# Graph attention with a folded key product on 8 cores: three of the four slices of the weights' product split in the head, moved around the transposes and the queries, and the head's loads made wider

## The chip, the cores and the metric

One Trainium2 chip, eight cores, one program on all of them. Each core computes 512 of the 4096 rows. The metric is the device time of the slowest core in microseconds (us), taken as the median of several executions. Engines are written as the profile writes them: PE (matrix engine), PEld (its weight loads), DVE (vector), ACT (scalar), POOL, SP (the engine that only issues DMAs here).

## The reference, cut to what matters

```
h   = relu(layernorm(x))                      # x: 4096 x 512
q   = h @ Wq.T + bq
k   = key @ Wk.T + bk
v   = value @ Wv.T + bv
s   = (q @ k.T) / 64 * adj                    # 4096 x 4096
s   = where(|s| < 1e-5, -1e9, s)
out = x + (softmax(s) @ v) @ Wm.T + bm
```

## The kernel before, in words

Two products are folded so that neither k nor v is ever formed. The queries are multiplied by Wk first, so the scores are (q Wk) key^T plus a constant for each row; and M = Wm Wv is formed once (`m_product`), so that the output is (P value) M plus a bias. Everything on a core is fp32, but most matmuls are done in three fp32r passes over a high and a low part of each operand (`three`: high x high, high x low, low x high). For that each operand is split: ACT copies it to fp32r (the "hi" part), DVE subtracts this from the original (the "lo" part), in this order, by `weight_to_hi` / `weight_to_lo` for weights and `piece_to_hi` / `piece_to_lo` for the streamed keys and values.

The head, up to the first scores, is what the change touches. Each engine runs its own list in program order and waits on semaphores:

- SP issues all loads, in the order in which they are to arrive: slice 0 of Wm and Wv (two transfers named opening and one named opening_rest), rows 0 to 127 of x, slice 1 of Wm and Wv, the other three row blocks of x, then slices 2 and 3 of Wm and Wv, the four slices of Wq and of Wk (each 128 x 512, 256 KB), and then the keys (`raw<-stream`) and adjacency (`rows<-adj_chunks`).
- PE: `m_product(0)`, (1), (2), the three of them on unsplit fp32; the 16 transposes of the normed x (L281); `m_product(3)` in three passes (L243, solo<-parts); the query product (L243, duo<-hq,parts, 48 matmuls); the product with Wk (L243, solo<-turned,parts, 48 matmuls); then the scores.
- DVE: the statistics of each block of x (L552, L553), the reciprocal root (L556 to L564), half of the normed blocks (L567), the low parts of Wm 3, Wv 3 and Wq 0 (L540), the low part of h (L577), and so on down to the low parts of the queries (L592) and the constants of the rows (L594, L596).
- ACT: a copy of ones (L453), the square root of the variance (L456) with its bias from POOL, the other half of the normed blocks (L459), the high parts of the weights (L403), of h (L468), of M (L473), of the queries (L481).

M occupies banks 4 to 7 until both of its parts have been taken; the product with Wk writes the same banks (the wait on `m_lo` in its first slice). The queries use banks 0 to 3, which the transposes used before.

After the head come 16 pairs of score blocks and then 16 pairs of value blocks on PE, each with work on ACT and DVE beside them, and the final product with M. None of that is changed.

Of the kernel before, what the change touches and what calls it, by code (L numbers as in the profile page):

```python
# [12 lines left out]
P = 128  # L13
# [14 lines left out]
UNSPLIT = 3  # L28
OPENING = 768
# [7 lines left out]
WEIGHT_SPLITS = [(i, k) for k in range(UNSPLIT, KC) for i in (WM, WV)] + [(i, k) for i in (WQ, WK) for k in range(KC)]  # L37
# [13 lines left out]
def build(nc, x, opening, opening_rest, weights, stream, adj_chunks, vecs_in, bm, out):  # L51
    with ExitStack() as ctx:
# [33 lines left out]
        head_in = [[sem(f"head_in{i}_{k}") for k in range(KC)] for i in range(4)]  # L86
        opening_in = [sem(f"opening_in{n}") for n in range(3)]
        x_in = [sem(f"x_in{t}") for t in range(T)]
# [4 lines left out]
        ident_zero, ident_ready, ones_ready, eps_ready, pool_set = (  # L93
            sem(s) for s in ("ident_zero", "ident_ready", "ones_ready", "eps_ready", "pool_set"))
# [4 lines left out]
        m_ready, m_hi, m_lo = sem("m_ready"), sem("m_hi"), sem("m_lo")  # L99
# [24 lines left out]

        def raw_weight(i, k):


            return scores[:, PAIRS + (2 * k + i if i in (WM, WV) else 4 * i + k), :]


        first_slices = scores[:, PAIRS:PAIRS + 2, :].rearrange("p a b -> p (a b)")
        first_wm = first_slices[:, 0:OPENING].rearrange("p (h c) -> p h c", h=2)[:, :, 0:D // 2]

        def first_wv(d):
            at = d * OPENING // 2 + D // 2 if d < 2 else OPENING + (d - 2) * P
            return first_slices[:, at:at + P]
# [41 lines left out]
        with nc.Block() as block:  # L178

            @block.sync  # L180
            def _(sp):
                def load_weight(i, k):
                    sp.dma_start(raw_weight(i, k), weights[bass.ts(KC * i + k, P), :]).then_inc(head_in[i][k], 16)  # L183

                def load_x(t):
                    sp.dma_start(rows[:, 0, t, :], x[bass.ts(t, P), :]).then_inc(x_in[t], 16)  # L186
# [26 lines left out]
                for k in range(2, KC):  # L213
                    load_weight(WM, k)
                    load_weight(WV, k)
                for i in (WQ, WK):
                    for k in range(KC):
                        load_weight(i, k)
# [14 lines left out]
                sp.dma_start(rows[:, 0, :, :], x.rearrange("(t p) d -> p t d", p=P)).then_inc(x_again, 16)  # L233
# [6 lines left out]
            def _(pe):  # L240
# [6 lines left out]
                def m_product(k):  # L247
                    for d in range(KC):
                        cut = slice(d * P, (d + 1) * P)
                        if k == 0:  # L250
                            if d != 1:
                                pe.wait_ge(opening_in[min(d, 2)], 16)
# [5 lines left out]
                        elif k < UNSPLIT:  # L258
                            if d == 0:
                                pe.wait_ge(head_in[WM][k], 16)  # L260
                                pe.wait_ge(head_in[WV][k], 16)
                            nc.tensor.matmul(bank(4 + d), raw_weight(WV, k)[:, cut], raw_weight(WM, k), start=False, stop=False)
# [21 lines left out]
                m_product(KC - 1)  # L284

                for k in range(KC):
# [3 lines left out]
                    for o in range(KC):  # L290
# [4 lines left out]
                        if k == KC - 1:  # L295
                            last.then_inc(q_ready, 1)

# [102 lines left out]
            def _(act):  # L400
                def weight_to_hi(i, k):
                    act.wait_ge(head_in[i][k], 16)
# [58 lines left out]
                for k in range(UNSPLIT, KC):  # L461
                    weight_to_hi(WM, k)
                    weight_to_hi(WV, k)
# [13 lines left out]
                piece_to_hi(1)  # L477
                act.wait_ge(vecs_here, 16)
                for o in range(KC):
                    act.wait_ge(q_ready, o + 1)  # L480
                    nc.scalar.activation(turned[:, o, 0, :], bank(o), ACT.Identity, bias=vecs[:, 0, o:o + 1]).then_inc(q_hi, 1)  # L481
                piece_to_hi(2)
# [48 lines left out]
            def _(dve):  # L531
# [37 lines left out]
                for k in range(UNSPLIT, KC):  # L569
                    weight_to_lo(WM, k)  # L570
                    weight_to_lo(WV, k)
# [9 lines left out]
                for d in range(KC):  # L581
                    dve.wait_ge(m_hi, d + 1)
                    less_hi(m_parts[:, d, 1, :], m_lo, bank(4 + d), m_parts[:, d, 0, :])
# [6 lines left out]
                for o in range(KC):  # L590
                    dve.wait_ge(q_hi, o + 1)
                    nc.vector.scalar_tensor_tensor(out=turned[:, o, 1, :], in0=bank(o), scalar=vecs[:, 0, o:o + 1],  # L592
                                                   in1=turned[:, o, 0, :].bitcast(F32), op0=ALU.add, op1=ALU.subtract).then_inc(q_lo, 1)
                link(nc.vector.tensor_scalar(row_bc[:, :], bank(0), vecs[:, 1, 0:1], bq_bk[:, :], ALU.mult, ALU.add))  # L594
# [217 lines left out]
            def _(pool):  # L812
                nc.gpsimd.memset(ones[:, :], 1.0).then_inc(ones_ready, 1)
# [4 lines left out]
                nc.gpsimd.memset(eps_bias[:, :], EPS).then_inc(eps_ready, 1)  # L818
# [34 lines left out]
```

## Time and profile before

| | |
|---|---|
| median of 3 runs | 238.82 us (238.47 to 238.96) |
| the profiled execution | 238.33 us; span of its slowest core (core 7) 236.6 us |
| spans of the eight cores | 235.6 to 236.6 us, granted TensorE clock 1.00 on all |
| PE busy | 228.8 us, 97% of the span |
| DVE busy | 193.0 us, 82% |
| ACT busy | 137.4 us, 58% |
| chain that ended last | PE 84%, DVE 5%, DMA 3%, ACT 2%, issue 2% |
| DMA | 32.95 MB, 139 GB/s over the span |

The span runs from the first to the last instruction of a core, and the device time holds 1.7 us more around it. PE is busy nearly always, so the chain of waits is mostly PE; the part of it that is not PE lies in the first 19 us, between 174 and 190 us, and at the very end. A busy share of PE says that an instruction was in flight on it, not that it worked at full rate.

### The profile page before, as it was taken

Reading aid. Unit: us, or ns where it says so; the run is one execution under the profiler, and the core shown is the slowest. Engines: PE = TensorE matmul, PEld = TensorE weight load, DVE = VectorE, ACT = ScalarE, POOL = GpSimd, SP = SyncE. Lnnn points to the kernel's source line nnn. Section 1 sums busy time; section 2 is a strip of 40 time slices with the busy share of each in tenths; the row PEclk is TensorE's granted clock in tenths of the full one; section 3 lists DMA queues with packets and bytes.
Section 4 is the critical chain, followed back from the end, with each engine's and each line's share of the span. In section 5 each row is a group of like instructions: output and inputs, shape, how many; then the busy total and the mean of one; then the engine's idle time right before and its main releaser. Section 6 shows DMA issues by size and latency. Waiting matters only on the chain.

```text
span 236.6 us, 2732 instructions; the slowest of 8 cores (235.6 to 236.6 us)
## 1 busy us (share of the span) xinstructions
PE 228.8 (97%) x1008; PEld 185.9 (79%) x1008; DVE 193.0 (82%) x208; ACT 137.4 (58%) x153; POOL 1.8 (1%) x10
## 2 busy tenths in 40 slices
PE   4998999999999999999999999999999999999994
PEld 3656887888888888888888888888888878888884
DVE  0449979665989888889886969999997999997952
ACT  2069765628767777667699979757219854001300
POOL 3000000000000000000000000000000000000000
PEclk9999999999999999999999999999999999999999
DMA  5999992265756657493740222224322630000022
GB/s 148 304 310 322 221 320 108 90 155 150 226 152 208 183 175 226 137 265 98 241 166 22 91 90 89 89 91 152 116 93 86 163 106 0 0 0 0 3 89 89
DMA packets 10333, 32.95 MB, mean 139 GB/s; under 512 B 1232, under 2 KB 1872, under 8 KB 9296
## 3 DMA queue, kind: packets, MB, share of 16 engines
q1 hardware_dynamic: 10320, 32.78, 45.3%
q8 instruction: 8, 0.13, 0.2%
q14 instruction: 5, 0.04, 0.1%
HBM read 31.73 MB, written 1.05 MB: 139 GB/s over the span
## 4 chain that ended last, share of the span: by engine, by line
PE 84%; DVE 5%; DMA 3%; ACT 2%; issue 2%; SPq 1%; DVEq 0%; ACTq 0%
PE duo L243 53%; PE solo L243 30%; DMA rows<-x 3%; DVE parts L540 2%; DVE scores L658 2%; ACT rows L459 1%; SPq L186 1%; ACT L456 1%; DVE hq L540 1%; ACT hq L450 0%; DVE sums L673 0%; PE duo L306 0%; SPq L183 0%; DVE solo L684 0%; SPq L205 0%
## 5 line engine op out<-in xcount | busy, mean ns | idle before, releaser
L243 PE MATMUL duo<-hq,parts 128*128 128x512 f32 x480 | 112.3, 390 | 0.0
L243 PEld LDWEIGHTS duo<-hq,parts 128*128 128x128 f32 x480 | 90.0, 188 | 18.6
L243 PE MATMUL solo<-turned,parts 128*128 128x512 f32 x192 | 46.8, 392 | 0.0
L243 PEld LDWEIGHTS solo<-turned,parts 128*128 128x128 f32 x192 | 36.0, 188 | 8.1 <-issue 0.7
L540 DVE TENSOR_TENSOR parts<-raw,parts 128x1024 fp32r<-128x1024 f32 x32 | 38.9, 1217 | 0.0
L243 PE MATMUL solo<-hq,parts 128*128 128x512 f32 x144 | 35.6, 392 | 0.3 <-DVE solo L684 0.3
L423 ACT ACTIVATE parts<-raw 128x1024 fp32r<-128x1024 f32 x32 | 33.4, 1049 | 0.9 <-DMA raw<-stream 0.9
L243 PEld LDWEIGHTS solo<-hq,parts 128*128 128x128 f32 x144 | 26.8, 188 | 6.2 <-DVE solo L684 0.7
L624 DVE TENSOR_TENSOR scores<-duo,rows 128x1024 f32<-128x1024 f32 x16 | 19.6, 1224 | 11.6 <-PE duo L243 11.4
L428 ACT ACTIVATE duo<-row_bc 128x1024 f32<-128x1024 f32 x16 | 16.4, 1027 | 21.6 <-DVE scores L624 21.6
L440 ACT ACTIVATE scores<-scores 128x1024 f32<-128x1024 f32 x16 | 16.9, 1056 | 13.3 <-DVE scores L658 13.2
L639 DVE TENSOR_TENSOR lowest<-lowest,scores 128x1024 f32<-128x1024 f32 x16 | 19.5, 1221 | 0.3
L673 DVE TENSOR_TENSOR sums<-sums,scores 128x1024 f32<-128x1024 f32 x14 | 17.1, 1222 | 0.9
L630 DVE SCALAR_TENSOR_TENSOR scores<-scores 128x1024 f32<-128x1024 f32 x13 | 15.8, 1216 | 0.0
L436 ACT ACTIVATE scores<-scores,steep_bias 128x1024 f32<-128x1024 f32 x13 | 15.0, 1154 | 0.4
L434 ACT ACTIVATE scores<-scores 128x1024 f32<-128x1024 f32 x13 | 13.6, 1046 | 0.0
L243 PE MATMUL duo<-turned,parts 128*128 128x512 f32 x48 | 13.3, 389 | 0.0
L540 DVE TENSOR_TENSOR hq<-scores,hq 128x1024 fp32r<-128x1024 f32 x8 | 9.7, 1218 | 3.4 <-ACT hq L450 3.4
L658 DVE TENSOR_TENSOR scores<-scores,solo 128x1024 f32<-128x1024 f32 x10 | 12.1, 1213 | 0.2 <-PE solo L334 0.2
L528 ACT ACTIVATE turned<-solo 128x512 fp32r<-128x512 f32 x3 | 1.8, 599 | 18.1 <-PE solo L243 18.1
L540 DVE TENSOR_TENSOR turned<-scores,turned 128x1024 fp32r<-128x1024 f32 x8 | 9.7, 1218 | 1.9 <-ACT turned L450 1.9
L243 PEld LDWEIGHTS duo<-turned,parts 128*128 128x128 f32 x48 | 9.0, 188 | 1.9
(98 smaller groups left out, 167.8 us busy)
## 6 DMA issues: line engine op xcount, KB each, us to landing
raw<-stream SPq DMA_DIRECT2D x32, 512.0 KB, 3.7
rows<-adj_chunks SPq DMA_DIRECT2D x8, 1024.0 KB, 6.8
scores<-weights SPq DMA_DIRECT2D x14, 256.0 KB, 8.1
rows<-x SPq DMA_DIRECT2D x4, 256.0 KB, 6.7
rows<-x SPq DMA_DIRECT2D x1, 1024.0 KB, 8.2
out<-rows SPq DMA_DIRECT2D x3, 256.0 KB, 2.1
scores<-opening SPq DMA_DIRECT2D x2, 192.0 KB, 2.6
out_bias<-bm SPq DMA_DIRECT2D x1, 256.0 KB, 15.0
```

What stands on the lines that cost most here:

```text
L243: last = nc.tensor.matmul(to, w(a), m(b), start=start and n == 0, stop=stop and n == len(PARTS) - 1, skip_group_check=seeds)
L423: nc.scalar.activation(piece_part(s, 0), raw[:, s % RAW, :], ACT.Copy).then_inc(piece_hi, 1)
L428: nc.scalar.activation(duo[g % 2][:, :, :], both(row_bc[:, :]), ACT.Copy).then_inc(seeded, 1)
L434: nc.scalar.activation(steep_of(g), pair_of(g), ACT.Abs).then_inc(abs_done, 1)
L436: nc.scalar.activation(steep_of(g), steep_of(g), ACT.Relu, bias=steep_bias[:, :], scale=-STEEP).then_inc(steep, 1)
L440: nc.scalar.activation(pair_of(g), pair_of(g), ACT.Exp, scale=-1.0 / SCORE_DIV).then_inc(exped, 1)
L540: nc.vector.tensor_tensor(to, x, dt_hi.bitcast(F32), ALU.subtract).then_inc(lo_sem, 1)
L624: nc.vector.tensor_tensor(pair_of(g), duo[g % 2][:, :, :], rows[:, c % 2, 2 * (g % 2):2 * (g % 2) + 2, :], ALU.mult).then_inc(scored, 1)
L630: nc.vector.scalar_tensor_tensor(out=pair_of(g), in0=steep_of(g), scalar=PENALTY, in1=pair_of(g), op0=ALU.min, op1=ALU.subtract).then_inc( ...
L639: nc.vector.tensor_tensor(lowest[:, :, :], lowest[:, :, :], pair_of(g), ALU.min).then_inc(low_done, 1)
L658: nc.vector.tensor_tensor(pair_of(g), pair_of(g), both(bank(4 if first else 1)), ALU.subtract).then_inc(shifted, 1)
L673: nc.vector.tensor_tensor(sums[:, :, :], pair_of(0) if g == 1 else sums[:, :, :], pair_of(g), ALU.add).then_inc(summed, 1)
```

## The change

Only slice 0 of the weights' product M stays unsplit; slices 1, 2 and 3 are split and done in three passes. `m_product(1)` stays ahead of the transposes, `m_product(2)` comes behind them, and `m_product(3)` moves behind the query product. The splits of slice 1 are put, on DVE, between the statistics of the first and the second half of x, and on ACT ahead of the square root. The parts of M are taken behind those of the queries. The loads are laid out so that two slices or two row blocks come in one transfer of 512 KB: opening (192 KB), the rest of slice 0 (320 KB), slice 1 of Wm and Wv, x in two halves, slice 2, Wq in two, slice 3, Wk in two. The first instruction of ACT is now a square root of the small bias, with the memset it needs put first on POOL.

```diff
-UNSPLIT = 3
-OPENING = 768
+OPENING = 384
+HEAD = 2 * KC
...
-WEIGHT_SPLITS = [(i, k) for k in range(UNSPLIT, KC) for i in (WM, WV)] + [(i, k) for i in (WQ, WK) for k in range(KC)]
+WEIGHT_SPLITS = [(i, k) for k in (1, 2) for i in (WM, WV)] + [(WQ, k) for k in range(KC)]
+WEIGHT_SPLITS += [(i, 3) for i in (WM, WV)] + [(WK, k) for k in range(KC)]
...
+        def head_piece(i, k):
+            return k if i in (WM, WV) else KC + 2 * (i - WQ) + k // 2
+        def home_of(n):
+            return scores[:, PAIRS + 2 * n:PAIRS + 2 * n + 2, :].rearrange("p a b -> p (a b)")
...
-            slot, at = (0, i) if i in (WM, WV) else ((1 if i == WQ else 3) + k // 2, k % 2)
+            slot, at = ((3 if k == 1 else 0), i) if i in (WM, WV) else ((1 if i == WQ else 3) + k // 2, k % 2)
...
-                for n in range(2):
-                    sp.dma_start(first_slices[:, n * OPENING // 2:(n + 1) * OPENING // 2],
-                                 opening[bass.ts(n, P), :]).then_inc(opening_in[n], 16)
-                sp.dma_start(first_slices[:, OPENING:2 * D], opening_rest).then_inc(opening_in[2], 16)
-                load_x(0)
-                load_weight(WM, 1)
-                load_weight(WV, 1)
-                for t in range(1, T):
-                    load_x(t)
...
+                sp.dma_start(home_of(0)[:, 0:OPENING], opening).then_inc(opening_in, 16)
+                sp.dma_start(home_of(0)[:, OPENING:2 * D], opening_rest).then_inc(head_in[0], 16)
+                load_weights(1)
+                for n in range(T // 2):
+                    sp.dma_start(rows[:, 0, 2 * n:2 * n + 2, :].rearrange("p t d -> p (t d)"),
+                                 x[bass.ts(n, P), :]).then_inc(x_in[n], 16)
+                load_weights(2)
+                load_weights(head_piece(WQ, 0))
...
                                 if d == 0 and h == 1:
-                                    pe.wait_ge(opening_in[1], 16)
+                                    pe.wait_ge(head_in[0], 16)
...
-                for k in range(KC - 1):
-                    m_product(k)
+                m_product(0)
+                m_product(1)
                 pe.wait_ge(ident_ready, 1)
...
-                m_product(KC - 1)
+                m_product(2)
...
+                m_product(3)
+
                 for k in range(KC):
                     weight_ready(pe, WK, k)
...
+                    if i == WK and k < 2:
+                        act.wait_ge(m_used, 1)
+                    elif i in (WM, WV) and k == KC - 1:
+                        act.wait_ge(m_used, 2)
...
+                act.wait_ge(eps_ready, 1)
+                nc.scalar.activation(std[:, 0:1], eps_bias[:, :], ACT.Sqrt).then_inc(root_there, 1)
                 act.wait_ge(ones_ready, 1)
                 nc.scalar.activation(ones_hi[:, :], ones[:, :], ACT.Copy).then_inc(ones_split, 1)
-                act.wait_ge(eps_ready, 1)
+                weight_to_hi(WM, 1)
+                weight_to_hi(WV, 1)
+                act.wait_ge(root_there, 1)
                 act.wait_ge(var_ready, T)
...
-                for d in range(KC):
-                    act.wait_ge(m_ready, d + 1)
-                    nc.scalar.activation(m_parts[:, d, 0, :], bank(4 + d), ACT.Copy).then_inc(m_hi, 1)
+                weight_to_hi(WM, 3)
+                weight_to_hi(WV, 3)
...
                     nc.scalar.activation(turned[:, o, 0, :], bank(o), ACT.Identity, bias=vecs[:, 0, o:o + 1]).then_inc(q_hi, 1)
+                for d in range(KC):
+                    act.wait_ge(m_ready, d + 1)
+                    nc.scalar.activation(m_parts[:, d, 0, :], bank(4 + d), ACT.Copy).then_inc(m_hi, 1)
...
                 for t in range(T):
-                    dve.wait_ge(x_in[t], 16)
+                    dve.wait_ge(x_in[t // 2], 16)
                     link(nc.vector.bn_stats(bn[:, t, :], rows[:, 0, t, :]))
                     nc.vector.bn_aggr(mean_var[:, t, :], bn[:, t, :]).then_inc(var_ready, 1)
+                    if t == 1:
+                        weight_to_lo(WM, 1)
+                        weight_to_lo(WV, 1)
```

PE, from the start of the program. In the rows of before, the x16 of L281 are the transposes, the x12 behind them is `m_product(3)`, the x48 is the query product, and the rows solo<-turned are the product with Wk:

```order
L256 MATMUL solo<-scores 128x256 x8
L262 MATMUL solo<-scores 128x512 x8
L281 MATMUL duo<-ident,rows 128x128 x16
L243 MATMUL solo<-parts 128x512 x12
L243 MATMUL duo<-hq,parts 128x512 x48
L243 MATMUL solo<-turned,parts 128x512 x24
```

and in the changed kernel:

```order
L260 MATMUL solo<-scores 128x256 x8
L246 MATMUL solo<-parts 128x512 x12
L282 MATMUL duo<-ident,rows 128x128 x16
L246 MATMUL solo<-parts 128x512 x12
L246 MATMUL duo<-hq,parts 128x512 x48
L246 MATMUL solo<-parts 128x512 x12
L246 MATMUL solo<-turned,parts 128x512 x24
```

Two unsplit slices ahead of the transposes have become one split slice, and a third group of 12 stands between the queries and the product with Wk.

DVE, from the start of the program to the normed blocks, before (each BN_STATS with its BN_AGGR is one block of x; L556 is the reciprocal that follows ACT's square root):

```order
L552 BN_STATS bn<-rows 128x6
L553 BN_AGGR mean_var<-bn 128x2
L552 BN_STATS bn<-rows 128x6
L553 BN_AGGR mean_var<-bn 128x2
L552 BN_STATS bn<-rows 128x6
L553 BN_AGGR mean_var<-bn 128x2
L552 BN_STATS bn<-rows 128x6
L553 BN_AGGR mean_var<-bn 128x2
L556 RECIPROCAL rstd<-std 128x4
```

and in the changed kernel:

```order
L567 BN_STATS bn<-rows 128x6
L568 BN_AGGR mean_var<-bn 128x2
L567 BN_STATS bn<-rows 128x6
L568 BN_AGGR mean_var<-bn 128x2
L555 TENSOR_TENSOR parts<-scores,parts 128x512 x2
L567 BN_STATS bn<-rows 128x6
L568 BN_AGGR mean_var<-bn 128x2
L567 BN_STATS bn<-rows 128x6
L568 BN_AGGR mean_var<-bn 128x2
L574 RECIPROCAL rstd<-std 128x4
```

The low parts of slice 1 now stand in the middle of the statistics.

ACT, the first instructions, before:

```order
L453 ACT_TABLE_LOAD
L453 ACTIVATE ones_hi<-ones 128x128
L456 ACT_TABLE_LOAD
L456 ACTIVATE std<-mean_var,eps_bias 128x4
L459 ACTIVATE rows<-rows,newton,rstd 128x512 x2
L403 ACTIVATE parts<-scores 128x512 x4
```

and in the changed kernel:

```order
L463 ACT_TABLE_LOAD
L463 ACTIVATE std<-eps_bias 128x1
L465 ACTIVATE ones_hi<-ones 128x128
L412 ACTIVATE parts<-scores 128x512 x2
L470 ACTIVATE std<-mean_var,eps_bias 128x4
L473 ACTIVATE rows<-rows,newton,rstd 128x512 x2
L412 ACTIVATE parts<-scores 128x512 x4
```

One table load instead of two stands in the head, and the two high parts of slice 1 come ahead of the square root.

## Rows read from the trace of the kernel before

**Rows 1.** Chain of waits to 34 us: start us, us, what was waited for.

```profile
4.46 7.59 DMA rows<-x
...
13.07 1.28 ACT L456
...
14.36 0.31 ACT std L456
...
15.70 1.52 ACT rows L459 x2
...
17.77 1.30 DVE parts L540 x2
...
19.21 3.01 PE solo L243 x12
22.22 10.88 PE duo L243 x48
33.10 1.00 PE solo L243 x4
```

**Rows 2.** Windows: PE, PEld, DVE, ACT, POOL busy (x count), clock, DMA share, GB/s.

```profile
33.10:172.00 138.90, 138.90 (x617) 114.68 (x617) 120.34 (x114) 99.57 (x102) 0.00 (x0) 1.00 0.47 147
172.00:190.00 18.00, 17.72 (x80) 14.32 (x79) 16.67 (x18) 12.36 (x14) 0.00 (x0) 1.00 0.41 116
190.00:221.00 31.00, 31.00 (x138) 25.63 (x138) 29.07 (x28) 6.94 (x9) 0.00 (x0) 1.00 0.05 18
```

**Rows 3.** Timeline of PE: start us, us, instruction, count, idle before it and releaser.

```profile
3.48 5.86 PE L256 MATMUL solo<-scores 128*128 128x256 f32 x16 [3.48 <-DMA scores<-opening]
9.18 7.40 PE L262 MATMUL solo<-scores 128*128 128x512 f32 x16
16.42 1.91 PE L281 MATMUL duo<-ident,rows 128*128 128x128 f32 x16
```

**Rows 4.** Timeline of DVE: statistics, and the pace of weight splits.

```profile
7.14 0.69 DVE L552 BATCH_NORM_STATS2 bn<-rows 128x6 f32<-128x512 f32 x1 [7.14 <-DMA rows<-x]
...
10.15 0.69 DVE L552 BATCH_NORM_STATS2 bn<-rows 128x6 f32<-128x512 f32 x1 [2.10 <-DMA rows<-x]
...
11.67 0.18 DVE L553 BATCH_NORM_AGGREGATE mean_var<-bn 128x2 f32<-128x6 f32 x1
...
12.80 0.18 DVE L553 BATCH_NORM_AGGREGATE mean_var<-bn 128x2 f32<-128x6 f32 x1
...
22.81 1.28 DVE L540 TENSOR_TENSOR parts<-scores,parts 128x512 fp32r<-128x512 f32 x2
```

**Rows 5.** Timeline of the issues on SP's queue.

```profile
2.10 0.43 SPq L186 DMA_DIRECT2D rows<-x  x1
...
3.52 1.38 SPq L186 DMA_DIRECT2D rows<-x  x3
```

**Rows 6.** L207 (opening_rest, 128 KB): time from issue to landing.

```profile
DMA to landing us min/median/max: 3.7/3.7/3.7
```

**Rows 7.** Windows of the head, columns as in rows 2.

```profile
4.50:9.00 4.50, 4.50 (x15) 3.65 (x13) 0.88 (x2) 0.00 (x0) 0.00 (x0) 1.00 0.90 277
17.00:18.00 1.00, 1.00 (x12) 1.00 (x11) 0.23 (x1) 1.00 (x3) 0.00 (x0) 1.00 1.05 375
```

**Rows 8.** PE's weight loads of L256, 3 to 7.7 us, then 8.1 to 9.1 us.

```profile
L256 PEld LDWEIGHTS solo<-scores 128*128 128x128 f32 x11 | 3.5, 334 | 4.3 <-DMA scores<-opening 3.5
...
L256 PEld LDWEIGHTS solo<-scores 128*128 128x128 f32 x4 | 0.8, 190 | 0.1
```

**Rows 9.** Timeline of ACT and DVE: parts of M, of the queries, row constants.

```profile
22.16 2.06 ACT L473 ACTIVATE m_parts<-solo 128x512 fp32r<-128x512 f32 x4
...
24.02 2.47 DVE L540 TENSOR_TENSOR m_parts<-solo,m_parts 128x512 fp32r<-128x512 f32 x4
...
31.16 2.67 ACT L481 ACTIVATE turned<-duo,vecs 128x512 fp32r<-128x512 f32 x4 [2.96 <-PE duo L243]
31.88 2.73 DVE L592 SCALAR_TENSOR_TENSOR turned<-duo,vecs,turned 128x512 fp32r<-128x512 f32 x4 [1.64 <-ACT turned L481]
```

More of the change, by code:

```diff
@@ L84, in build @@
         solo = [ctx.enter_context(nc.psum_tensor(f"solo{i}", [P, 512], F32)) for i in range(4)]
-        head_in = [[sem(f"head_in{i}_{k}") for k in range(KC)] for i in range(4)]
-        opening_in = [sem(f"opening_in{n}") for n in range(3)]
-        x_in = [sem(f"x_in{t}") for t in range(T)]
+        head_in = [sem(f"head_in{n}") for n in range(HEAD)]
+        opening_in = sem("opening_in")
+        x_in = [sem(f"x_in{n}") for n in range(T // 2)]
         raw_in = [sem(f"raw_in{s}") for s in range(RAW)]
@@ L98, in build @@
         h_turned, h_hi, h_lo = sem("h_turned"), sem("h_hi"), sem("h_lo")
-        m_ready, m_hi, m_lo = sem("m_ready"), sem("m_hi"), sem("m_lo")
+        m_used, m_ready, m_hi, m_lo = sem("m_used"), sem("m_ready"), sem("m_hi"), sem("m_lo")
         q_ready, q_hi, q_lo = sem("q_ready"), sem("q_hi"), sem("q_lo")
@@ L181, in _, with load_weights @@
             def _(sp):
[L182 to L186, printed above, removed]
+                def load_weights(n):
+                    sp.dma_start(home_of(n), weights[bass.ts(n - 1, P), :]).then_inc(head_in[n], 16)
                 def load_piece(s):
@@ L232, in _ @@
                 sp.wait_ge(masked, PAIRS)
-                sp.dma_start(rows[:, 0, :, :], x.rearrange("(t p) d -> p t d", p=P)).then_inc(x_again, 16)
+                sp.dma_start(rows[:, 0, :, :].rearrange("p (n t) d -> p n (t d)", n=T // 2),
+                             x.rearrange("(n p) c -> p n c", p=P)).then_inc(x_again, 16)
                 for n, (t, cut) in enumerate(STORES):
@@ L270, in m_product @@
                                 last.then_inc(m_ready, 1)
-                for k in range(KC - 1):
-                    m_product(k)
+                            elif d == KC - 1:
+                                last.then_inc(m_used, 1)
+                m_product(0)
+                m_product(1)
                 pe.wait_ge(ident_ready, 1)
@@ L460, in _ @@
                                          scale=rstd[:, t:t + 1]).then_inc(normed_too, 1)
-                for k in range(UNSPLIT, KC):
-                    weight_to_hi(WM, k)
-                    weight_to_hi(WV, k)
+                weight_to_hi(WM, 2)
+                weight_to_hi(WV, 2)
                 weight_to_hi(WQ, 0)
@@ L568, in _ @@
                                             ALU.subtract, ALU.mult).then_inc(normed, 1)
-                for k in range(UNSPLIT, KC):
-                    weight_to_lo(WM, k)
-                    weight_to_lo(WV, k)
+                weight_to_lo(WM, 2)
+                weight_to_lo(WV, 2)
                 weight_to_lo(WQ, 0)
@@ L580, in _ @@
                 weight_to_lo(WQ, 3)
-                for d in range(KC):
-                    dve.wait_ge(m_hi, d + 1)
-                    less_hi(m_parts[:, d, 1, :], m_lo, bank(4 + d), m_parts[:, d, 0, :])
+                weight_to_lo(WM, 3)
+                weight_to_lo(WV, 3)
                 for k in range(KC):
@@ L593, in _ @@
                                                    in1=turned[:, o, 0, :].bitcast(F32), op0=ALU.add, op1=ALU.subtract).then_inc(q_lo, 1)
+                for d in range(KC):
+                    dve.wait_ge(m_hi, d + 1)
+                    less_hi(m_parts[:, d, 1, :], m_lo, bank(4 + d), m_parts[:, d, 0, :])
                 link(nc.vector.tensor_scalar(row_bc[:, :], bank(0), vecs[:, 1, 0:1], bq_bk[:, :], ALU.mult, ALU.add))
@@ L812, in _ @@
             def _(pool):
+                nc.gpsimd.memset(eps_bias[:, :], EPS).then_inc(eps_ready, 1)
                 nc.gpsimd.memset(ones[:, :], 1.0).then_inc(ones_ready, 1)
@@ L833 @@
     stream = np.concatenate([keys, values], axis=0)
-    weights = np.concatenate([np.asarray(L0_gnn_Wm).T, np.asarray(L0_gnn_Wv), np.asarray(L0_gnn_Wq).T, np.asarray(L0_gnn_Wk)], axis=0)
+    slices = lambda a: np.asarray(a).reshape(-1, P, D)
+    beside = lambda blocks: np.concatenate([np.concatenate(two, axis=1) for two in zip(blocks[0::2], blocks[1::2])], axis=0)
+    wm, wv = slices(np.asarray(L0_gnn_Wm).T), slices(L0_gnn_Wv)
+    weights = beside([s for k in range(1, KC) for s in (wm[k], wv[k])] + list(slices(np.asarray(L0_gnn_Wq).T)) + list(slices(L0_gnn_Wk)))
     vecs = np.stack([np.asarray(v).reshape(KC, P).T for v in (L0_gnn_bq, L0_gnn_bk, L0_gnn_bv)], axis=1).reshape(P, 3 * KC)
-    wm, wv = weights[0:P], weights[D:D + P]
-    opening = np.concatenate([np.concatenate([wm[:, 0:D // 2], wv[:, 0:P]], axis=1),
-                              np.concatenate([wm[:, D // 2:], wv[:, P:2 * P]], axis=1)], axis=0)
+    opening = np.concatenate([wm[0][:, 0:D // 2], wv[0][:, 0:P]], axis=1)
+    opening_rest = np.concatenate([wm[0][:, D // 2:], wv[0][:, P:]], axis=1)
     x, adj = np.asarray(x), np.asarray(adj)
@@ L843 @@
         chunks = adj[mine].reshape(ROWS, C, SUBS, P).transpose(1, 3, 2, 0).reshape(C * P, SUBS * ROWS)
-        arrays = {"x": x[mine], "opening": opening, "opening_rest": wv[:, 2 * P:], "weights": weights, "stream": stream, "adj_chunks": chunks, "vecs_in": vecs,
+        arrays = {"x": beside(slices(x[mine])), "opening": opening, "opening_rest": opening_rest, "weights": weights, "stream": stream, "adj_chunks": chunks, "vecs_in": vecs,
                   "bm": np.asarray(L0_gnn_bm)}
```

38 lines of the change are left out of this document (15 added, 23 removed).

## The prediction, made before the changed kernel ran

> **What bounds the kernel now.** I read the chain of waits first. It starts with the landing of the last block of x at 12.05 us, goes through its statistics, 1.28 us of ACT's table load, the square root, the normed blocks, and the splits of slice 3 on ACT and then DVE, and reaches PE at 19.21 us with `m_product(3)`; from there the queries follow at 22.22 and the product with Wk at 33.10, all PE [rows 1]. So there are two regimes. Up to 19.21 us the end is set by x: PE waits for the results of a chain through DMA, DVE and ACT. From 19.21 us PE itself sets it. The windows say how firmly: from 33.1 to 172 us PE is busy for 138.90 of 138.90 us, from 172 to 190 for 17.72 of 18.00, from 190 to 221 for all of it [rows 2]. Two rules follow. What is taken off PE ahead of 19.21 us is worth nothing unless the x chain gets shorter too, and what is added to PE behind it costs its full length, since there is only 0.28 us of idle time up to 221 us in which a delay could vanish.
>
> The timeline of PE shows what lies ahead of the transposes now: slice 0 from 3.48 to about 9.2 us, slices 1 and 2 unsplit from 9.18 to 16.58, and the transposes at 16.42 [rows 3]. Unsplit slices are slow (below), but these stand in time in which PE has nothing else to do.
>
> **The change, part by part.** I number the places by what PE does: M1, M2, M3 are the slices of the product, T the transposes, Q the queries, K the product with Wk.
>
> *PE's work.* A pass of 128 x 512 takes 10.88 / 48 = 0.227 us [rows 1], so a split slice of 12 is 2.72 us. An unsplit slice takes at most 7.40 / 2 = 3.70 us [rows 3]. Ahead of T two unsplit slices (7.40) become one split one (2.72). Between T and Q a split slice stays what it was. Between Q and K a slice of 2.72 us is new. The total is up to 7.40 + 2.72 - 3 x 2.72 = 1.96 us shorter, but by place it is -4.68 us where PE waits for x and +2.72 us where PE is the bound.
>
> *When can T and Q begin.* This hangs on the x chain, so I work that out on core 7. In bytes on the one queue, the second block of x now has 1.57 MB issued up to its end (slice 0, first block, slice 1 of both, itself), and it landed at 10.15 us, as its statistics start then after a wait [rows 4]. In the changed kernel the first half of x, two blocks in one transfer, ends at the same 1.57 MB (slice 0, slice 1, two blocks). I take the same landing, 10.15. The second half ends at 2.10 MB like the last block now, thus at 12.05.
>
> DVE then has, in order: two blocks of statistics, 11.67 + 0.18 - 10.15 = 1.70 us [rows 4]; two low parts of slice 1, 1.28 us [rows 4]; two more blocks of statistics, 1.70 us. That is 10.15 + 4.68 = 14.83, and the second half of x has landed 1 us before DVE comes to it. Now the statistics end at 12.80 + 0.18 = 12.98 [rows 4]. So this part is 1.85 us later: the two splits, and the first block's statistics, which today run at 7.14 in an idle gap [rows 4] and are now delayed to 10.15 by sharing a transfer.
>
> Against it the table load goes. It stands at 13.07 on the chain for 1.28 us [rows 1]; with the square root as ACT's first function the load falls in the opening, in the place of the one that is there. ACT's root starts 0.09 us behind the statistics, at 14.92 instead of 14.36. Net: the x chain is 0.56 us longer. What is late next is unchanged in form (root, reciprocal, normed blocks, four splits on ACT, low parts on DVE), so PE gets the low part of slice 2 at 19.21 + 0.56 = 19.77.
>
> *Is PE there in time.* M0 may lose a little: its second half-column now waits for one transfer of 320 KB. opening_rest, which ends at the same 0.52 MB today, was issued at 1.64 and needed 3.7 us [rows 6], so it may be 5.3 before PE goes on, where it had started at 3.48. That is up to 1 us, M0 ends by about 10.2 to 11.3, and it costs nothing because M1 has to wait for the low part of Wv at 13.13. M1 runs 13.2 to 15.9, T about 17 to 18.9 (1.91 us [rows 3], the last normed block at 17.8), both ahead of 19.77. Cover for M1 is about 3 us.
>
> *From there on.* M2 19.77 to 22.8, Q to 33.10 + 0.56 = 33.66, M3 2.72 us, K starts at 36.38 instead of 33.10: **+3.28 us**.
>
> *The new wait in K.* Its first slice needs M's parts out of banks 4 to 7. ACT takes the queries' high parts first (31.16 + 2.67 now, 34.4 after), then M's at 0.52 us each, no faster than M3 delivers them every 0.68; DVE has the queries' low parts until 34.61 + 0.56 = 35.2 and then M's at 0.62 each [rows 9]: 35.8, 36.4, 37.0, 37.7. K's four blocks want them at 36.4, 37.1, 37.7, 38.4. Cover 0.6 us; I cost the wait at nothing, with 0 and +0.7 as its bounds. Behind DVE's four instructions stand the row constants for K's third slice, 2.5 us later in a stage that is itself 3.3 later, so that is no loss.
>
> *Splits.* Four more high and four more low parts. Those of slice 2 take the place of slice 3's; those of slice 3 take the place of M's parts during Q. Nothing.
>
> *Loads.* 14 transfers of weights and 4 of x are 11 in all with slice 0. An issue takes 0.43 to 0.46 us and the last x is issued at 4.4 [rows 5], 7.6 before it lands [rows 1], so SP's issuing isn't the limit. What wider rows do to the flow this trace can't show alone: from 4.5 to 9 us the queue moved 277 GB/s, the best microsecond of the head had 375 [rows 7]. Bounds: at 277 nothing changes (0). If everything behind the opening (0.20 MB at 3.48) flowed at 375 GB/s, 1.38 MB would take 3.7 us, x's first half would land at 7.15 and the chain would be 3.0 us shorter: +0.28 in total. Upward, a transfer counts as landed only when its slowest sixteenth is, so half a microsecond (+0.5). I take 0, since the same bytes stand ahead of the same block and the better rate was reached with rows of the old width too.
>
> The Trainium skill, DMA: Bandwidth & Descriptors, section "Anatomy of one DMA", puts a transfer at about 2.0 us plus its bytes at 436 GB/s. By it 1.57 MB issued from 0.74 would be there at 6.35 us as an estimate, and the sum would come out at -0.5 us. The trace disagrees: 0.79 MB, which the same reckoning puts at 4.5 us, landed at 7.14 [rows 4].
>
> The sum is +3.28 on a profiled execution of 238.33 us (span 236.6): 241.6. That execution lies 0.49 under the median of 238.82, so I predict 238.82 + 3.28 = **242.1 us**, a ratio of 1.014.
>
> **The rivals.**
>
> *A. Faster: x lands early, and the shorter work of PE counts.* The point from which it decides: the root must start 2.72 us earlier than now, at 11.64, so x's first half must be there by 11.64 - 0.09 - 4.68 = 6.87 us. Beyond that PE takes over, and the change is worth at most 1.96 us of PE's work and the 1.28 us load, 235.6 us. Landing at 6.35 gives 238.3, the time that the skill's estimate leads to. For it: the table load is really on the chain. Against it: 0.79 MB landed at 7.14, and twice that would have to land sooner. 5 in 100.
>
> *B. Slower, but by less.* Wider transfers raise the rate, first half of x between 7.2 and 9.4 us: 239.1 to 241.3. The rise of the rate from 277 to 375 in the head speaks for it; that both were had with narrow rows speaks against. Its lower end touches no change. 15 in 100.
>
> *C. Slower by more: PE comes late or at half pace.* Its first 11 loads of L256 take 334 ns each and the four behind 8.1 us take 190, at a column for the clock that reads 1.00 [rows 8]: PE starts slow after idling and nearly doubles its pace later. The changed kernel has a pause in front of M1, from about 10.5 to 13.2 us. Should M1 run at half pace throughout, it is 5.44 us, T ends at 20.5, and M2 begins 0.8 later than in the forecast: 242.9. With M0's pause, the wait in K (+0.7) and a late x (+0.5) added, 244. 20 in 100.
>
> The Trainium skill, TensorE: Matmul & The Clock Gate, section "Why this matters for your kernels", warns that a long pause between bursts of matmuls sends the clock from 2.4 back to 1.2 GHz. Once PE has begun, this trace has no pause of its own beyond 1 us up to 172 us, so it can't be weighed here; by it rival C is real but most of the price is hidden ahead of 19.77.
>
> *D. The change doesn't do what it says.* The table of functions loaded for the root could fail to serve the copies behind it. ACT's list has one load where two were, so I leave this out.
>
> **How the numbers follow.** Forecast 60 in 100, its own range 241.4 to 242.8 (x's first half between 9.5 and 10.8 us). The range to hold 8 in 10: down to 240.3, which takes in more than half of B, and up to 243.8, nearly all of C. A measurement of this kernel tells 0.2% (0.5 us) from no change. Faster is A, 0.05; same is the low end of B, 0.03; slower is the rest, 0.92.
>
> **What would show it.** Right: the square root starts at 14.9, with no table load in front of it, behind statistics that come one after another from about 10.2 us with two splits inside; PE idles between M0 and about 13.2 us; the M2 group starts at 19.8 and the K group at 36.4, with M3 between; everything behind it shifted by 3.3 us, and PE's busy time down while the span is up. Wrong: x's first half landing before 9 us (B), before 6.9 (A); PE passes of 0.45 us in M1 or M2, or a wait on m_lo in K (C); or a gap that closes again between 36 us and the end, which would break the reading of rows 2.

## The result, and the profile after

The changed kernel takes 241.86 us (241.37 to 242.91, 5 runs) against 238.82: a ratio of 1.0134, 95% interval 1.011 to 1.0158, thus 3.0 us slower. The forecast was 242.1. In some executions of several of these kernels, the kernel before among them, the granted clock sat at 0.81 on some cores for most of the span; all ratios leave those executions out. The profiled execution took 241.69 us. Its page and the spans by core:

```profile
span 239.9 us, 2752 instructions; the slowest of 8 cores (238.5 to 239.9 us)
...
PE 230.1 (96%) x1016; PEld 189.3 (79%) x1016; DVE 195.4 (81%) x212; ACT 138.8 (58%) x157; POOL 1.8 (1%) x10
```

```profile
core 0: 238.5 us, clock 1.000
...
core 2: 239.9 us, clock 0.986
...
core 4: 239.8 us, clock 0.993
```

Before, all eight cores stood at clock 1.00 and within 1 us of each other. Now five of them show less than 1.000, and the slowest is core 2. The chain of waits of core 2 (start us, us, what), which answers to [rows 1]:

```profile
2.10 7.92 DMA rows<-x
...
10.04 0.71 DVE bn L567
...
11.75 1.19 DVE parts L555 x2
...
13.07 5.46 PE solo L246 x12
18.53 1.90 PE duo L282 x16
20.43 2.77 PE solo L246 x12
23.20 10.88 PE duo L246 x48
34.08 7.93 PE solo L246 x35
```

The table load and the square root are gone from it, and the two low parts of slice 1 and slice 1 itself are on it: the x12 at 13.07, which takes 5.46 us, where the x12 at 20.43 takes 2.77. The last row is slice 3 and the first of Wk's product in one. The timeline of the same core (start us, us, engine, line, operation):

```profile
10.04 0.69 DVE L567 BATCH_NORM_STATS2 bn<-rows 128x6 f32<-128x512 f32 x1 [10.04 <-DMA rows<-x]
...
11.66 1.26 DVE L555 TENSOR_TENSOR parts<-scores,parts 128x512 fp32r<-128x512 f32 x2
...
13.07 5.46 PE L246 MATMUL solo<-parts 128*128 128x512 f32 x12 [3.25 <-DVE parts L555]
...
14.64 0.30 ACT L470 ACTIVATE std<-mean_var,eps_bias 128x4 f32<-128x4 f32 x1 [5.64 <-DVE mean_var L568]
...
20.19 3.01 PE L246 MATMUL solo<-parts 128*128 128x512 f32 x12
...
33.91 2.88 PE L246 MATMUL solo<-parts 128*128 128x512 f32 x12
...
36.63 5.60 PE L246 MATMUL solo<-turned,parts 128*128 128x512 f32 x24
```

Windows of core 2 (PE, PEld, DVE, ACT, POOL busy, then granted clock, DMA share, GB/s):

```profile
12.00:13.00 1.00, 0.00 (x0) 0.00 (x0) 1.00 (x3) 0.00 (x0) 0.00 (x0) 0.50 1.03 332
...
14.00:18.00 4.00, 4.00 (x11) 3.06 (x10) 2.25 (x9) 2.33 (x5) 0.00 (x0) 0.50 0.98 315
18.00:19.00 1.00, 1.00 (x7) 0.80 (x6) 0.96 (x2) 1.00 (x4) 0.00 (x0) 0.64 0.98 324
19.00:20.00 1.00, 1.00 (x12) 1.00 (x10) 0.93 (x2) 0.57 (x2) 0.00 (x0) 1.00 0.90 236
```

```profile
36.60:176.00 139.40, 139.40 (x620) 115.03 (x619) 120.78 (x114) 100.31 (x103) 0.00 (x0) 1.00 0.43 138
```

From 36.6 us to 176 PE is busy without a gap, as it was from 33.1 in [rows 2], so what is lost by then is lost. In the kernel before the product with Wk began at 32.77 on this core, 3.86 us earlier:

```profile
32.77 5.70 PE L243 MATMUL solo<-turned,parts 128*128 128x512 f32 x24
```

And core 0, PE alone:

```profile
12.44 3.01 PE L246 MATMUL solo<-parts 128*128 128x512 f32 x12 [1.99 <-DVE parts L555]
15.91 1.94 PE L282 MATMUL duo<-ident,rows 128*128 128x128 f32 x16 [0.47 <-DVE rows L585]
18.86 3.01 PE L246 MATMUL solo<-parts 128*128 128x512 f32 x12 [1.01 <-DVE parts L555]
...
32.59 2.88 PE L246 MATMUL solo<-parts 128*128 128x512 f32 x12
35.30 5.60 PE L246 MATMUL solo<-turned,parts 128*128 128x512 f32 x24
```

In the kernel before slice 3 stood here on the same core:

```profile
18.89 3.00 PE L243 MATMUL solo<-parts 128*128 128x512 f32 x12
```

Here slice 1 takes 3.01 us, and slice 2 starts at 18.86. The core loses the 2.71 us from 32.59 to 35.30 and little else: its span went from 236.0 to 238.5. That is partly luck of this execution, since x's first half landed at 9.41 us on this core, 0.76 earlier than the second block before, and so paid for a longer chain behind it.

### The profile page after: what moved, and what is told of

The parts are those of the page before. It is cut to its first block, busy times and chain, and to the rows that moved or that the text cites. A ratio compares the mean times of both kernels' runs of the same rounds, so it can differ in the third digit from the quotient of the medians.

```text
span 239.9 us, 2752 instructions; the slowest of 8 cores (238.5 to 239.9 us)
## 1 busy us (share of the span) xinstructions
PE 230.1 (96%) x1016; PEld 189.3 (79%) x1016; DVE 195.4 (81%) x212; ACT 138.8 (58%) x157; POOL 1.8 (1%) x10
## 4 chain that ended last, share of the span: by engine, by line
PE 87%; DVE 5%; DMA 3%; issue 2%; ACT 1%; SPq 1%; DVEq 0%; ACTq 0%
PE duo L246 52%; PE solo L246 33%; DMA rows<-x 3%; DVE parts L555 2%; DVE scores L677 2%; PE duo L282 1%; DVE bn L567 1%; DVE hq L555 0%; ACT hq L459 0%; DVE sums L692 0%; PE duo L310 0%; DVE solo L703 0%; DVE rows L827 0%; PE duo L338 0%; PE solo L332 0%
## 5 line engine op out<-in xcount | busy, mean ns | idle before, releaser
L246 PE MATMUL solo<-parts 128*128 128x512 f32 x36 | 11.3, 476 | 3.3 <-DVE parts L555 3.3
L246 PEld LDWEIGHTS solo<-parts 128*128 128x128 f32 x36 | 8.2, 234 | 5.5 <-issue 3.6
```

The costliest lines, as they stand in the source:

```text
L246: last = nc.tensor.matmul(to, w(a), m(b), start=start and n == 0, stop=stop and n == len(PARTS) - 1, skip_group_check=seeds)
```

## The experiments

Times compare with the kernel before on the same chip. "Landing" is the moment at which DVE starts the first statistics that waited for a part of x, and "root" is ACT's square root of the variance. The mean over the cores is that of the eight cores of the profiled execution, where nothing else is said.

**1. The slice behind the queries.** The changed kernel without slice 3's product, so that M holds three of its four slices (cut; the signals of slice 3 are moved to slice 2, and two waits of ACT are changed with them):

```diff
-                m_product(3)
```

> The changed kernel without the slice 3 product behind the queries (12 matmuls left out, so M is summed over three slices; the splits of slice 3 are still made). Theory (behind 19 us what stands on PE costs its full length): 2.72 us less than the changed kernel, 239.1 us, and the product with Wk starts where the query product ends. Rival (part of slice 3 hides a wait of the product with Wk for M's or the queries' parts): the gain is under 2 us, 239.9 us or more.

Measured: 242.86 us, ratio 1.0177 (1.0163 to 1.019). Nothing was gained; it is even slower than the changed kernel. PE on its slowest core (core 1):

```profile
22.81 11.04 PE L246 MATMUL duo<-hq,parts 128*128 128x512 f32 x48
36.11 7.32 PE L246 MATMUL solo<-turned,parts 128*128 128x512 f32 x24 [2.25 <-DVE m_parts L554]
```

The query product is over at about 33.8, and the product with Wk waits until 36.1 for the low part of M, which DVE makes only behind the queries' parts. PE stood idle for 2.25 to 2.26 us at this place on all eight cores. On three of them, core 1 among them, the product then runs slowly, 7.3 us for 24 matmuls where the changed kernel needs 5.60, at a granted clock of 0.50. On the other five it takes 5.7, for instance on core 4:

```profile
36.12 5.72 PE L246 MATMUL solo<-turned,parts 128*128 128x512 f32 x24 [2.25 <-DVE m_parts L554]
```

So the rival was right about this run: the new place of M's parts is a second cost of nearly the size of slice 3, and slice 3 lies on top of it. That the time is even above the changed kernel's goes with the cores at half pace: they had the three longest spans, 240.3 to 241.1 us, the five others 238.6 to 239.5.

**2. The same with M's parts back in their old place**, during the query product, on ACT and DVE.

> The kernel of the run without the slice 3 product, with M's parts taken ahead of Wk's splits, during the query product, as in the kernel before, instead of behind the queries' parts (M is summed over three slices). That run had gained nothing, since the product with Wk waited 2.3 to 2.7 us for M's parts. Theory (slice 3 costs its 2.72 us of PE time, and the place of M's parts is a second cost that hides exactly under it): the product with Wk starts where the query product ends and the time is 2.7 us less than the changed kernel on the same chip, 239.2 us. Rival (something else holds the product with Wk, the queries' parts or Wk's splits): a wait of 2 us stays, 241 us or more.

Measured: 239.42 us, against 242.38 for the changed kernel on the same chip (below): 2.96 us less, ratio to the kernel before 1.0032 (1.0021 to 1.0044). On its slowest core (core 2):

```profile
23.92 11.04 PE L246 MATMUL duo<-hq,parts 128*128 128x512 f32 x48
34.80 5.66 PE L246 MATMUL solo<-turned,parts 128*128 128x512 f32 x24
```

No wait is left between the two. The slowest core of each execution enters the 2.96; in the mean of all cores and executions the spans differ by 2.7 us (236.8 against 239.5), which is slice 3's 2.72. Slice 3 costs its PE time, and it costs that only where nothing else fills the same place.

**3. The changed kernel again, on that chip.**

> The changed kernel itself once more, to have it on the same chip as the other three. Every theory: 1.011 to 1.016 of the kernel before, 241.4 to 242.6 us.

Measured: 242.38 us, ratio 1.0173 (1.0143 to 1.0202), above the 1.016 that was expected at most; the interval overlaps that of the first chip. On one core of the profiled execution x's first half landed at 13.49 us, and this core had the longest span, 242.6 us, where the other seven had 238.9 to 240.1. Slice 1's weights were late on it too: ACT's first high part begins at 12.25 us, on the seven others between 7.5 and 8.6. ACT, then DVE of this core:

```profile
12.25 1.15 ACT L412 ACTIVATE parts<-scores 128x512 fp32r<-128x512 f32 x2 [9.82 <-DMA scores<-weights]
...
13.49 0.69 DVE L567 BATCH_NORM_STATS2 bn<-rows 128x6 f32<-128x512 f32 x1 [13.49 <-DMA rows<-x]
```

**4. The low parts in the middle of the statistics.** The changed kernel with DVE's two low parts of slice 1 ahead of all statistics.

```diff
+                weight_to_lo(WM, 1)
+                weight_to_lo(WV, 1)
                 for t in range(T):
...
-                    if t == 1:
-                        weight_to_lo(WM, 1)
-                        weight_to_lo(WV, 1)
```

> The changed kernel with DVE's two low parts of slice 1 ahead of all statistics instead of in their middle. Slice 1's weights are there at 7.8 us, x's first half at 9.4 to 10.5, so they fit ahead of it. Theory (the two splits in the middle are on the x chain): the root starts 1.2 us earlier, at 12.8 to 13.4, slice 2 follows 4.85 us later; slice 1 follows slice 0 with no pause, so the granted clock stays at 1.00. 1.2 us for the chain and up to 0.7 for the clock: 240.0 to 240.7 us, I take 240.2. Rival (the chain is set by the landing of x's second half): gain under 0.5 us, 241.4 us.

Measured: 262.31 us. In all seven executions two or four cores, in neighbouring pairs, had a mean clock of 0.88, so the time says nothing of this step, and the expected 240.2 stays untested. None of the eleven executions of the changed kernel had such cores, though only the order of two instructions differs; why is open. The head can be read, since on the profiled execution's four such cores the clock fell to 0.81 only behind 22 us. The spans of its other four cores are 238.8, 238.6, 237.8 and 238.4 us, and on core 0:

```profile
8.45 1.29 DVE L555 TENSOR_TENSOR parts<-scores,parts 128x512 fp32r<-128x512 f32 x2 [8.45 <-ACT parts L412]
...
10.34 0.70 DVE L569 BATCH_NORM_STATS2 bn<-rows 128x6 f32<-128x512 f32 x1 [0.59 <-DMA rows<-x]
...
13.73 0.30 ACT L470 ACTIVATE std<-mean_var,eps_bias 128x4 f32<-128x4 f32 x1 [4.79 <-DVE mean_var L570]
...
15.63 3.26 PE L282 MATMUL duo<-ident,rows 128*128 128x128 f32 x16 [2.70 <-DVE rows L584]
```

From the landing of x's first half to the square root it is 3.39 us, where the changed kernel has 4.60 on every core: the two low parts had cost 1.21 us of the x chain. On the cores where x's second half came later it is up to 3.73 us, 3.49 in the mean. The kernels of experiment 8 have the low parts first too, and there the mean is 3.39 and 3.50. So the theory of the x chain holds, and not the rival, that the second half's landing sets it: the chain is 1.1 us shorter in the mean. The pause of PE isn't gone, it has moved from in front of slice 1 to in front of the transposes (0.65 to 2.70 us). On cores 0 and 5 they then run slowly, 3.26 and 3.49 us for 16 instead of 1.91, on the six others in 1.94, for instance on core 3:

```profile
15.80 1.94 PE L282 MATMUL duo<-ident,rows 128*128 128x128 f32 x16 [2.25 <-DVE rows L584]
```

**5. The table load, put back into the changed kernel.**

The edit, cut; the two waits that belong to this line go with it or move behind the copies:

```diff
-                nc.scalar.activation(std[:, 0:1], eps_bias[:, :], ACT.Sqrt).then_inc(root_there, 1)
```

> The changed kernel without its early square root: the table load stands in front of the root again. Theory (behind the change's longer statistics the x chain sets slice 2 with its whole length): root and slice 2 come 1.28 us later, the time is 1.2 us more than the changed kernel's, 243.2 us, ratio 1.018 to 1.021. Rival (the load hides, since PE comes late at half pace anyway): 242.3 us, ratio 1.015.

Measured: 242.82 us, ratio 1.0186 (1.0172 to 1.02), in the lower part of what the theory said. The changed kernel itself did not run on this chip: against its 1.0134 on one chip the ratio is 1.2 us more, against its 1.0173 on another 0.3 us, so the time alone leaves the size open. The trace shows it. The load is back in front of the root, which now stands 5.88 us behind the landing (5.98 on core 1), 1.28 more than 4.60, and the product with Wk starts 27.2 us behind the landing in the mean, where it was 26.0 in both profiles of the changed kernel:

```profile
15.61 1.28 ACT L468 ACT_TABLE_LOAD   x1 [4.71 <-DVE mean_var L566]
16.91 0.30 ACT L468 ACTIVATE std<-mean_var,eps_bias 128x4 f32<-128x4 f32 x1
```

**6. The table load, taken from the kernel before**, which changes nothing else in it.

> The kernel before with one thing of the change: the square root of the small bias as ACT's first function, so that the table load of 1.28 us leaves the x chain. Theory (two regimes): the root starts at 12.8 to 13.1 instead of 14.1 to 14.4 us, but PE's transposes still end at 18.3, because the second unsplit slice waits for its weights until 12.9; so slice 3 starts at 18.3 instead of 19.2 and the gain is 0.7 to 0.9 us: 238.0 us. Rival (the x chain alone sets the end): the whole 1.28, 237.5 us. Rival (the load was hidden anyway): 238.8 us.

Measured: 238.31 us against 238.83, ratio 0.9975 (0.9965 to 0.9985). This is the one version faster than both kernels. Its slowest core (core 2):

```profile
13.33 0.30 ACT L458 ACTIVATE std<-mean_var,eps_bias 128x4 f32<-128x4 f32 x1 [10.90 <-DVE mean_var L555]
...
14.18 3.67 PE L262 MATMUL solo<-scores 128*128 128x512 f32 x8 [0.98 <-DMA scores<-weights]
...
17.69 1.91 PE L281 MATMUL duo<-ident,rows 128*128 128x128 f32 x16
...
19.36 0.94 PE L243 MATMUL solo<-parts 128*128 128x512 f32 x3
```

Slice 3 no longer starts 4.85 us behind the root but 6.03: PE sets it, since the second unsplit slice waits until 14.18 for its weights, and the transposes run when it is done. In the mean over the cores it is 5.64 us instead of 4.85, so 0.8 of the 1.28 us off the x chain went to the next bound and 0.5 was gained, as the theory had it, though it had asked for 0.7 to 0.9.

**7. The wide loads alone, on the kernel before.**

> The kernel before with the change's loads alone (slices in pairs, x in two halves); the order on PE, ACT's table load and the splits are as before. Theory (the same bytes ahead of the same block land at the same time, and the first block's statistics lose their early place): the square root 0.5 us later, slice 3 too, 239.3 us. Rival (wider rows make the flow faster): x's halves land 0.5 us or more before the second and fourth block do now, 238.8 us or less.

The ratio is 1.0049 (1.003 to 1.0068), above the 1.003 that was expected, but this kernel had a fault of its own. On its slowest core ACT stood ready and waited for slice 3's weights, which the change loads behind Wq's:

```profile
18.54 2.19 ACT L406 ACTIVATE parts<-scores 128x512 fp32r<-128x512 f32 x4 [0.72 <-DMA scores<-weights]
```

In the changed kernel this order is harmless, as slice 3 is needed late. With it put right:

```diff
+                load_weights(3)
                 load_weights(head_piece(WQ, 0))
                 load_weights(head_piece(WQ, 2))
-                load_weights(3)
```

> The kernel before with the change's wide loads alone, slice 3's weights ahead of Wq's as before. Theory (the first block's statistics lose their early place, the flow is no faster): the square root 0.5 to 0.7 us later than in the kernel before, slice 3 starts 4.85 us behind it, 239.3 us, ratio 1.002 to 1.003. Rival (wide rows land sooner or later than the same bytes do now): the root is off this by 0.5 us or more either way, 238.8 or 239.9 us.

Measured: 239.5 us, ratio 1.0044 (1.003 to 1.0057): wide loads cost 1.0 us by themselves, somewhat more than the 0.7 that was expected. The root stands 4.7 us behind the landing of x's first half in the mean over the cores; before it stood 3.9 behind that of the second block. That is the first block's statistics, now behind a shared transfer. The landing itself, 10.3 against 10.2 us, is nearly the same.

**8. Slice 1 split early, slices 2 and 3 where they were.** The change's loads, early root and split slice 1 with the low parts first; slice 2 unsplit ahead of the transposes, slice 3 between them and the queries, M's parts in their old place.

> The change's loads, its early square root and its split slice 1 (its low parts ahead of the statistics), but slice 2 unsplit ahead of the transposes and slice 3 between them and the queries, as in the kernel before. Theory (what counts is that no slice stands behind 19 us and that the x chain has lost the table load; then slice 2's weights, landing at 13 to 14 us, set the transposes): the query product starts at about 21.2 us instead of 22, 238.2 us, like the run with the early square root alone. Rival (the split slice 1 frees PE 0.7 us sooner and this counts): 237.5 us. Rival (DVE's and ACT's added splits delay the chain): 239 us or more. Should the granted clock sit at 0.81 for the most of the span, as in the run with the low parts first, the time is near 260 us and only undisturbed cores are compared.

The ratio is 1.0102 (1.0071 to 1.0133), from two executions: slower than the theory and the first rival, and in the range of the last one, though not for its reason. It had the same late weights: on its slowest core ACT waited for them until 17.87, and slice 3, behind a pause of 1.83 us, took 4.30 instead of 3.0 us. With the load moved:

> The run with slice 1 split early, slice 2 unsplit and slice 3 between transposes and queries, with one line moved: slice 3's weights are loaded ahead of Wq's, as in the kernel before. In that run ACT had waited for them until 17.9 us on the slowest core, and slice 3 began at 19.7 to 20.6. Theory (this landing was its loss): slice 3 follows the transposes at 18.3 to 18.9 and the time is 238.1 us, 0.6 under the kernel before. Rival (the whole flow of loads is late with wide rows): ACT still waits for slice 3 until 17.3 or later, 238.8 us or more.

Measured: 238.44 us against 238.56, ratio 0.9992 (0.998 to 1.0003), no difference that can be told. Most cores did what was expected (slice 3 at 17.6 to 19.0, spans 234.7 to 236.1), but core 0 had 236.7:

```profile
5.83 6.08 PE L259 MATMUL solo<-scores 128*128 128x256 f32 x14 [1.04 <-DMA scores<-opening_rest]
11.56 3.11 PE L245 MATMUL solo<-parts 128*128 128x512 f32 x12
...
14.51 3.59 PE L264 MATMUL solo<-scores 128*128 128x512 f32 x8
...
19.61 3.01 PE L245 MATMUL solo<-parts 128*128 128x512 f32 x12
```

There the rest of slice 0, one transfer of 320 KB, was in use only from 5.83 us, so slice 0 ended late and pushed all of PE's row. The slowest of eight cores decides, and with PE as the bound the wide opening seems to count; no run with the old opening in this kernel tests it.

**9. The pause in front of slice 1 filled** with six unsplit matmuls whose results nothing uses.

```diff
                 m_product(0)
+                for _ in range(6):
+                    nc.tensor.matmul(bank(0)[:, 0:D // 2], first_wv(0), first_wm[:, 0, :], start=True, stop=True)
                 m_product(1)
```

> The changed kernel with six unsplit 128x256 matmuls of slice 0 added behind it, written to bank 0, which the transposes write later; they do nothing but keep PE at work between slice 0 and slice 1. Theory (the pause in front of slice 1 lets the granted clock fall to 0.50 on some cores, and that delays the slowest core): the clock stays at 1.00 on all cores, slice 1 takes 3.0 us on all, and the slowest core comes down by 0.7 us or less: 241.2 us, more even from run to run. Rival (the clock costs nothing, all of it is hidden ahead of slice 2, and the slowest core is slow for when x landed): 241.9 us. Rival (the added work delays slice 1): 242.3 us or more.

Ratio 1.0131 (1.0113 to 1.015), from two executions, the same as the changed kernel's 1.0134 on another chip. On six of the eight cores slice 1 now takes 3.0 to 3.1 us, core 2 for one:

```profile
11.46 2.75 PE L275 MATMUL duo<-scores 128*128 128x256 f32 x12
14.11 2.99 PE L246 MATMUL solo<-parts 128*128 128x512 f32 x12
```

On two the filling ended 2.0 us or more too soon and the clock fell all the same (4.4 and 4.6 us), so the expectation of 1.00 on all cores failed. But on all eight slice 2 starts 4.84 to 4.86 us behind the root: the clock costs nothing on any of them. The time is the rival's 241.9, but that the clock costs nothing in the median isn't shown by it. No core had a mean clock under 0.992 here, the profiled spans lay close together (239.6 to 240.1 us), and x's first half landed at 10.6 us in the mean, 0.7 later than in the changed kernel's profile, which can hide a gain.

## Why the prediction was right, and where not

*Two regimes.* Held. On core 2 the product with Wk starts 3.86 us later than before and its span is 3.8 us longer; nothing was given back in 200 us.

*Slice 3, +2.72.* Held as a sum: 2.72 us from 33.91 to 36.63, and 2.96 by experiment 2 (2.7 in the mean of all cores). But the step beside it, the new wait in K costed at nothing with 0.6 us of cover, hid more than it said. The wait was zero only because slice 3 stood in front of it: with slice 3 gone PE waited 2.25 us, so the cover was 0.5. I had priced the two edits one by one, when they were two fillings of the same 2.7 us; experiment 1 showed it.

*The x chain, +0.56.* Right in kind, and its parts can now be priced from landing to root. Before: 3.9 us behind the second block, in the mean. First block's statistics behind a shared transfer, +0.8 (experiment 7); two low parts, +1.2 (4); the table load, -1.28 (5). That makes 4.6, and 4.60 was measured, against 4.77 in the forecast. x's first half landed at 9.4 to 10.5 us, 9.9 in the mean over the cores, where I took 10.15; the second block had landed at 10.2 in the mean. So the flow was 0.3 us quicker at this place, in this execution; in the profiles of the other kernels with these loads the mean is 10.0 to 10.6. Slice 2 starts 0.42 us later than slice 3 did, in the mean over the cores. On core 7, for which +0.56 was worked out, it came to nothing: landing 9.74, root 14.33 against 14.36 before.

*Loads.* In this profile x's first half landed at 9.41 us or later on every core, so neither rival A (before 6.9) nor B (before 9) came about. The Trainium skill (DMA: Bandwidth & Descriptors, section "Anatomy of one DMA") states its fit for one transfer that GpSimd issues; here SP issued a row of them. The estimate of 6.35 us by it is 3 us and more too early against the 9.4 to 10.5 measured.

*Rival C.* This was given as another case, and it happened in part, with the 0.45 us passes that were named as a sign of it. PE stood idle for 3.25 us in front of slice 1 on core 2, the clock granted there was 0.50 (1.2 of 2.4 GHz) from 12 to 18 us, and slice 1 took 5.46 us, as priced. Slice 2 then began 5.55 us behind the root instead of 4.85: 0.70 us, priced at 0.8. On the four other cores at 0.50 slice 1 took 4.4 to 4.6 us and slice 2 came at 4.84 to 4.85: hidden. The Trainium skill (TensorE: Matmul & The Clock Gate, section "Why this matters for your kernels") says that a long pause between bursts halves the clock; this trace agrees on five of the eight cores, with the row of 0.50 above for core 2, while core 1 kept 1.00 through a pause of 2.94 us.

*How the number came out.* Partly by cancelling, so by luck. I reckoned core 7, +3.28; it lost 2.69 up to the product with Wk, slice 3 and nothing of the x chain. The mean over the cores is 3.15. The slowest was another core, with a clock that fell or x landing late (core 4: x at 10.54, +4.09), which I had not worked out by core. In ten of the eleven executions of the changed kernel, on both chips, the slowest core has a mean clock of 0.984 to 0.986. In the two profiled ones these are the cores where slice 1 took 5.46 us, with slice 2 then 0.70 and 0.86 us late, and the one where x landed at 13.49. So, as far as the mean clock tells, what rival C describes, PE at half pace or a late x, was part of nearly every time measured, while the sum had it at nothing. "PE's busy time down" holds on core 0 (229.3 to 227.9) and fails on core 2 (228.1 to 230.1), where half pace lengthens what PE does.

## What to carry to other kernels

Ask of each edit in which regime it stands: 4.7 us of PE work taken from where PE waits gave nothing, 2.7 added where PE is the bound cost 2.7. When a wait is costed at nothing, name what covers it and price it with the cover gone, since the cover may be another of the change's own edits. The cheapest part of the change, a dummy first function that puts a table load where ACT is idle, was worth 0.5 us alone; the next bound, PE's unsplit slices and the landing of their weights, kept the other 0.8. And work out the slowest core, not a typical one: here it is the core that a pause or a late landing has hit.

## What the runs showed of the hardware

- A pause of PE can cost twice, and its length alone doesn't say whether it will. In experiment 1 PE was idle for 2.25 to 2.26 us in front of Wk's product on all eight cores. On three the granted clock then fell to 0.50 and 24 matmuls took 7.3 us instead of 5.7, 1.6 us on top of the wait; on five it stayed at 1.00. In the changed kernel core 1 kept 1.00 through 2.94 us of idling, and core 3 fell to 0.50 after 1.98:

```profile
12.74 3.00 PE L246 MATMUL solo<-parts 128*128 128x512 f32 x12 [2.94 <-DVE parts L555]
...
12.84 4.57 PE L246 MATMUL solo<-parts 128*128 128x512 f32 x12 [1.98 <-DVE parts L555]
```

- Half pace is free only where the engine has slack behind it. Slice 1 ran slowly on five of the eight cores of the changed kernel; on four (4.4 to 4.6 us) slice 2 was no later, on core 2 (5.46 us) it was 0.70 us late.
- One core's landings in one execution can be late by themselves. In experiment 3 slice 1's weights were in use from 12.25 us and x's first half from 13.49 on core 1, against 7.5 to 8.6 and 9.7 to 10.9 on the seven others, with the same bytes ahead of them, and though by 9 us this core's DMA engines had moved no fewer bytes (1.9 MB) than the others' (1.6 to 1.9). What held them up is open.
